# Kept positions looked up by rank, and the first two top-16 lists of an iteration placed anew

## What was changed

`code` and its table of candidates go. A kept position (0 to 52 in the list of candidates) is turned into a row and a column of the 16 x 16 square by two tables of 16, each looked up by a subtraction and an unsigned minimum. In every iteration from the second on, the list of tile 0 is made whole ahead of the token stage; the list of tile 1 is made in the steps that lie between the token stage's operations, from the similarities in another buffer (`sim_1`, the storage of `pt`), and ends in block 0; tiles 2 and 3 have their lists in blocks 1 and 2. Block 3 has none. `LATE` falls by two, and the numbers of tiles that ScalarE fills in a step change.

```diff
-LATE = TU + 1
+LATE = TU - 1
-ACT_LATER = (2, 2) + (STEPS - 2) // 2 * (4, 3)
+ACT_LATER = [(4, 4, 4, 4) + (STEPS - 4) // 2 * (3, 2), (2, 2) + (STEPS - 2) * (3,), (2, 2) + (STEPS - 2) * (3,),
+             (2, 2) + (STEPS - 2) // 2 * (3, 2)]
...
+BIAS_AT, BIAS_AT_FIRST, BIAS_AT_HEAD = 2, 0, 7
...
-KEYS_AT = {2: 1, 3: 2, 4: 1, 5: 2, 6: 2, 7: 2, 8: 2, 9: 2, 10: 2, 11: 1}
-KEYS_EXP, KEYS_TURN = 10, 12
-KEYS_AT_FIRST = {4: 2, 5: 2, 6: 2, 7: 2, 8: 2, 9: 1}
-KEYS_EXP_FIRST, KEYS_TURN_FIRST = 8, 10
+HEAD_AT = {0: 2, 1: 2, 2: 2, 3: 2, 4: 1}
+HEAD_EXP, HEAD_TURN = 4, 5
+KEYS_AT = {2: 1, 3: 1, 4: 1, 5: 1, 6: 1, 7: 2, 8: 2, 9: 2, 10: 1, 11: 1}
+KEYS_EXP, KEYS_TURN = 11, 12
...
+        def head_at(p, k, near, far):
+            return (4 * (p - 1) + 1, 1) if near and k == 0 else None
         def list_at(p, k, near, far):
-            if not near or (k == BLOCKS - 1 and not far):
-                return None
-            t = k if far else k + 1
-            return 4 * (p - 1) + t, t, t > 0
+            t = k + 1
+            return (4 * (p - 1) + t, t, True) if near and k and t < 4 else None
...
# TensorE, head of an iteration
                 if near:
-                    pe.wait_ge(s["xm_ready"], p)
-                    ...
-                    sims(4 * (p - 1), 0)
-                    if not far:
-                        turn_keys(4 * (p - 1))
+                    sims_0(p, far)
+                    sims_1(p)
                 if now:
-                    tok(p, near, units[0])
-                    prep(p, units[1], units[2])
+                    project(p)
+                if near:
+                    turn_keys(4 * (p - 1))
+                    pe.wait_ge(s["idx_ready"], 4 * (p - 1) + 1)
+                if now:
+                    tok(p, units[0])
+                    prep(p, near, units[1], units[2])
...
# VectorE, topk
-                pairs_of(cs, tv)
-                yield
-                cn.wait()
-                pairs_of(cc, code)
-                cn.link(V.tensor_copy(at_cand, con[0:HT, C_IOTA:C_IOTA + CAND]))
...
-                for hg in range(H // 2):
-                    yield
-                    cn.wait()
-                    kf = keyf[:, 2 * hg:2 * hg + 2, :].rearrange("p h m -> p (h m)")
-                    cn.step(V.tensor_tensor(eq3, kf.unsqueeze(2).to_broadcast([HT, 2 * TOP, CAND]),
-                                            at_cand.unsqueeze(1).to_broadcast([HT, 2 * TOP, CAND]), ALU.is_equal))
-                    cn.step(V.tensor_tensor(eq4, eq4, cc[:, 2 * hg:2 * hg + 2, :].unsqueeze(2)
-                                            .to_broadcast([HT, 2, TOP, CAND]), ALU.mult))
-                    cn.link(V.tensor_reduce(kf, eq3, AX.X, ALU.add))
+                for table in (rows, cols):
+                    yield
+                    cn.wait()
+                    cn.step(V.tensor_tensor(below, keyf[:, :, :].unsqueeze(3).to_broadcast([HT, H, TOP, TOP]),
+                                            table.unsqueeze(2).to_broadcast([HT, H, TOP, TOP]), ALU.subtract))
+                    cn.link(V.tensor_reduce(keyf[:, :, :].bitcast(U32), below.bitcast(U32), AX.X, ALU.min))
+                cn.wait()
+                cn.link(V.scalar_tensor_tensor(
+                    out=keyf[:, :, :], in0=keyf[:, :, :], scalar=-1.0, op0=ALU.mult, op1=ALU.add,
+                    in1=con[0:HT, C_HOFF:C_END].rearrange("p (h m) -> p h m", h=H)))
...
# VectorE, head of an iteration
                 if near:
-                    steps = topk(4 * (p - 1))
-                    if not far:
-                        for _ in steps:
-                            pass
-                        keys_turned(4 * (p - 1), 0)
+                    for _ in topk(4 * (p - 1), sim):
+                        pass
+                    keys_turned(4 * (p - 1), 0)
+                    steps = topk(4 * (p - 1) + 1, sim_1)
```

More of the change, by code:

```diff
@@ L90 @@
 C_BATCH = C_ROWS + 2 * BLOCKS
-C_IOTA = C_BATCH + 2
-C_HOFF = C_IOTA + CAND
+C_ROW = C_BATCH + 2
+C_COL = C_ROW + TOP
+C_HOFF = C_COL + TOP
 C_END = C_HOFF + H * TOP
@@ L111, in constants @@
         c[:, C_BATCH + b] = r // C == b
-    c[:, C_IOTA:C_IOTA + CAND] = np.arange(CAND)
-    c[:, C_HOFF:C_END] = np.repeat(np.arange(H) * NK * NK, TOP)
+    begins = [o for i0, n, m in TIES for o in range(sum(n_ * m_ for i_, n_, m_ in TIES if i_ < i0),
+                                                    sum(n_ * m_ for i_, n_, m_ in TIES if i_ <= i0), m)]
+    c[:, C_ROW:C_ROW + TOP] = np.array(begins) * NK * NK
+    c[:, C_COL:C_COL + TOP] = np.arange(TOP) * NK * NK
+    c[:, C_HOFF:C_END] = np.repeat(np.arange(H) * NK * NK, TOP) + NK * NK - 1
     return c
@@ L202, in build @@
         tv, ti = sb("tv", [HT, 2, H, TOP]), sb("ti", [HT, 2, H, TOP], U32)
-        code = sb("code", [HT, 2, H, TOP])
-        fv, fi = tv[:, 0, :, :], ti[:, 0, :, :]
-        ff, keyf = code[:, 0, :, :], code[:, 1, :, :]
+        fv, fi = tv[:, 0, :, :], sb("fi", [HT, H, TOP], U32)
+        ff, keyf = sb("ff", [HT, H, TOP]), sb("keyf", [HT, H, TOP])
         idx = sb("idx", [P, 4, HT], U32)
@@ L223, in build @@
         sim = e_keys[0:HT, 0:2 * H * NK]
+        sim_1 = pt[:, :, :].rearrange("p a n -> p (a n)")[:, 0:2 * H * NK]
         cs = e_keys[0:HT, 1024:1024 + H * CAND].rearrange("p (h c) -> p h c", h=H)
-        cc = psum[0:HT, 6, 0:H * CAND].rearrange("p (h c) -> p h c", h=H)
-        at_cand = psum[0:HT, 6, H * CAND:H * CAND + CAND]
+        rows = psum[0:HT, 6, 0:H * TOP].rearrange("p (h a) -> p h a", h=H)
+        cols = psum[0:HT, 6, H * TOP:2 * H * TOP].rearrange("p (h b) -> p h b", h=H)
         at_eq = sb("at_eq", [P, 2 * H * P])
@@ L331, in tile_at, with act_tiles @@
             return ((p - 2, k + 2) if far else None) if k < 2 else ((p - 1, k - 2) if near else None)
+        def head_at(p, k, near, far):
+            return (4 * (p - 1) + 1, 1) if near and k == 0 else None
         def list_at(p, k, near, far):
-            if not near or (k == BLOCKS - 1 and not far):
-                return None
-            t = k if far else k + 1
-            return 4 * (p - 1) + t, t, t > 0
-        def act_tiles(near):
-            return ACT_LATER if near else ACT_FIRST
+            t = k + 1
+            return (4 * (p - 1) + t, t, True) if near and k and t < 4 else None
+        def act_tiles(k, near):
+            return ACT_LATER[k] if near else ACT_FIRST
         def shared(p, k, near, j):
-            full, of = [sum(a < GR for a in tiles) for tiles in (ACT_FIRST, ACT_LATER)]
-            done = sum(a < GR for a in act_tiles(near)[:j + 1])
-            return (BLOCKS * full + (BLOCKS * (p - 1) + k) * of if near else k * full) + done
+            full, of = sum(a < GR for a in ACT_FIRST), [sum(a < GR for a in tiles) for tiles in ACT_LATER]
+            done = sum(a < GR for a in act_tiles(k, near)[:j + 1])
+            return (BLOCKS * full + (p - 1) * sum(of) + sum(of[:k]) if near else k * full) + done
         @block.sync
@@ L414, in _, with sims_0, sims_1 @@
             act.wait_ge(s["setup_done"], 1)
+            def sims_0(p):
+                act.wait_ge(s["topk_done"], 4 * (p - 1) + 1)
+                act.wait_ge(s["av_ready"], BLOCKS * p + 1)
+                copy_sims(4 * (p - 1))
+            def sims_1(p, far):
+                if far:
+                    act.wait_ge(s["y_read"], 4 * (p - 1) - 1)
+                copy_sims(4 * (p - 1) + 1, (1, 2), sim_1)
             def tok(p):
@@ L422, in tok, with copy_sims @@
                 nc.scalar.activation(small[0:HT, 4, 0:4], small[0:HT, 3, 0:4], ACT.Sqrt).then_inc(s["tok_sqrt"], 1)
-            def copy_sims(q):
+            def copy_sims(q, banks=(6, 7), to=sim):
                 act.wait_ge(s["sims_ready"], q + 1)
-                act.wait_ge(s["topk_done"], q + 1)
-                nc.scalar.copy(sim[:, 0:512], b6[0:HT, :])
-                nc.scalar.copy(sim[:, 512:1024], b7[0:HT, :]).then_inc(s["sims_read"], 1)
+                for i, bank in enumerate(banks):
+                    ins = nc.scalar.copy(to[:, 512 * i:512 * i + 512], psum[0:HT, bank, :])
+                ins.then_inc(s["sims_read"], 1)
             def exp_kept(q):
@@ L446, in blk @@
                 n, lst, tile = BLOCKS * p + k, list_at(p, k, near, far), tile_at(p, k, near, far)
+                head = head_at(p, k, near, far)
                 q, t, fresh = lst or (None, None, False)
@@ L450, in blk @@
                         act.wait_ge(s["quad_free"], n * STEPS + j + 1)
-                        for g in range(act_tiles(near)[j]):
+                        for g in range(act_tiles(k, near)[j]):
                             ins = nc.scalar.activation(d[:, j % RING, g, :].rearrange("p (h a b) -> p h a b", h=H, a=QA),
@@ L458, in blk @@
                             act.wait_ge(s["av_ready"], n + 1)
+                        act.wait_ge(s["topk_done"], q + 1)
                         copy_sims(q)
-                    if lst and j == (KEYS_EXP if fresh else KEYS_EXP_FIRST):
```

(137 more changed lines are left out.)

19 lines of the change are left out of this document (10 added, 9 removed).

## What the kernel has to compute

```python
# x: (16, 256, 64) float32; WIN = 9 leaves 248 tokens of each of 16 sequences
h = tok(x)                                    # windowed additive attention over 9 neighbours
h = h + attn(layernorm(h))                    # 8 heads, scores by the L1 distance of every pair of tokens
h = h + ffn(layernorm(h))

def ffn(x):                                   # product keys: 8 heads, 64 + 64 keys, table of 8 * 4096 rows
    q = (x @ Wq) * 64 ** -0.5                 # 8 heads of 64
    sim = einsum(x @ Wq_pk, pk_keys)          # (2, b, n, 8, 64)
    scores, idx = top_k(sim, 16)              # both halves
    index = idx[0][..., :, None] + 64 * idx[1][..., None, :]      # 16 x 16 candidates
    score = scores[0][..., :, None] + scores[1][..., None, :]
    final_scores, pk_idx = top_k(score.reshape(b, n, 8, 256), 16)
    ind = take_along_axis(index, pk_idx) + head * 4096
    w = softmax(final_scores)
    k = einsum(w, keys_table[ind]); v = einsum(w, values_table[ind])   # 128 gathered rows a token
    return causal_attention(q, k, v) @ Wo
```

## The kernel as it stood

| what | value |
|---|---|
| median of 3 runs | 5583.09 us (5574.23 to 5584.63) |
| the profiled execution, its span | 5581.72 us, 5579.9 us |
| GpSimd busy | 3777.9 us, 68% |
| PE busy, weight loads | 3688.0 us, 2414.4 us |
| ScalarE busy, VectorE busy | 3330.8 us, 3205.2 us |
| chain that ended last | POOL 45%, issue 18%, PE 16%, ACT 11%, DVE 9% |
| first `MAX8` of the first list, first gather | 408.51 us, 459.99 us |
| the matmuls of the token scores (L547), iterations 1 and 2 | start at 466.60 and 1042.07 us |
| last matmuls of the chain (L633) | start at 5569.84 us |

### Profiler output for the unedited kernel

How to read it: one execution, slowest core, us unless ns; L and a number is a source line. 1 busy time by engine, 2 the same in 40 slices (tenths; PEclk the granted TensorE clock), 3 DMA queues, 4 the chain that set the end, 5 groups by cost and what they waited for, 6 DMA issues and landing times.

```text
span 5579.9 us, 121575 instructions
## 1 busy us (share of the span) xinstructions
PE 3688.0 (66%) x49160; PEld 2414.4 (43%) x49160; DVE 3205.2 (57%) x9976; ACT 3330.8 (60%) x2902; POOL 3777.9 (68%) x3977
## 2 busy tenths in 40 slices
PE   5974777677766777677766777677767777323223
PEld 3553444444443444444444444444444444222213
DVE  5667663556656666556656666556655666334421
ACT  3654878487757777477747777477757777000000
POOL 0005776667777777777777777777777777777774
PEclk8986888788878888788878888788878888555555
DMA  1001111111121111211121111211121111111111
GB/s 28 2 11 36 54 54 44 51 45 53 55 63 53 54 54 55 62 55 54 54 62 54 54 54 55 62 54 54 54 63 54 54 54 55 53 54 53 53 53 36
DMA packets 141698, 282.13 MB, mean 51 GB/s; under 512 B 71952, under 2 KB 73104, under 8 KB 141104
## 3 DMA queue, kind: packets, MB, share of 16 engines
q0 software_dynamic: 127216, 260.96, 16.5%
q1 hardware_dynamic: 10880, 11.42, 0.7%
q10 hardware_dynamic: 3008, 1.61, 0.2%
HBM read 272.71 MB, written 1.02 MB: 49 GB/s over the span
## 4 chain that ended last, share of the span: by engine, by line
POOL 45%; issue 18%; PE 16%; ACT 11%; DVE 9%; DMA 1%; ACTq 0%; POOLq 0%; DVEq 0%; PEldq 0%
POOL g_rows L400 45%; ACT ring L452 10%; PE psum L652 8%; DVE at_eq L1028 1%; DVE at_eq L1026 1%; PE psum L739 1%; PE psum L744 1%; PE psum L659 1%; DVE code L1030 1%; PE psum L525 1%; DVE ring L1093 1%; PE psum L633 1%; PE psum L749 1%; DMA g_rows<-in_tables,idx 0%; PE psum L612 0%
## 5 line engine op out<-in xcount | busy, mean ns | idle before, releaser
L400 POOL DMA_INDIRECT g_rows<-in_tables,idx x3968 | 3773.8, 951 | 1748.8 <-issue 1202.3
L452 ACT ACTIVATE ring<-qp,nx1t 128x1984 f32<-128x1984 f32 x1580 | 2932.5, 1941 | 240.4 <-PE psum L652 144.1
L652 PE MATMUL psum<-ring,wpat 128*32 128x248 f32 x32768 | 2143.6, 422 | 813.9 <-ACT ring L452 556.6
L652 PEld LDWEIGHTS psum<-ring,wpat 128*32 128x32 f32 x32768 | 1136.1, 123 | 1721.2 <-ACT ring L452 602.0
L1093 DVE TENSOR_SCALAR ring<-qp,x1t 128x1984 f32<-128x1984 f32 x468 | 882.6, 1918 | 61.8 <-PE psum L652 52.3
L525 PE MATMUL psum<-g_rows,wz 128*32 128x128 f32 x7936 | 330.9, 312 | 650.6 <-DMA g_rows<-in_tables,idx 592.7
L440 ACT ACTIVATE sm<-psum,small 124x124 f32<-124x124 f32 (+1 forms) x256 | 103.9, 411 | 1017.5 <-DVE small L1057 999.9
L859 DVE COPY acc<-psum 128x128 f32<-128x128 f32 (+1 forms) x256 | 73.7, 288 | 960.7 <-PE psum L525 937.0
L525 PEld LDWEIGHTS psum<-g_rows,wz 128*32 128x32 f32 x7936 | 269.2, 125 | 715.2 <-issue 622.9
L866 DVE COPY kvt<-psum 128x128 f32<-128x128 f32 (+1 forms) x256 | 72.6, 283 | 616.4 <-PE psum L534 596.9
L982 DVE FIND_INDEX8 ti<-tv,e_keys 124x8 uint32<-124x64 f32 (+1 forms) x1536 | 295.5, 215 | 0.0
(11 more groups left out here) (171 smaller groups left out, 3591.6 us busy)
## 6 DMA issues: line engine op xcount, KB each, us to landing
g_rows<-in_tables,idx POOLq DMA_INDIRECT x3968
ring<-in_x SPq DMA_DIRECT2D x32, 279.0 KB
ring<-in_xT SPq DMA_DIRECT2D x8, 128.0 KB
out_h<-outb SPq DMA_DIRECT2D x32, 31.0 KB
g_rows<-in_wpkT POOLq DMA_DIRECT2D x2, 128.0 KB, 6.4
wqh<-in_wqvT ACTq DMA_DIRECT2D x2, 128.0 KB, 8.1
wvf<-in_wqvT ACTq DMA_DIRECT2D x2, 128.0 KB, 7.7
wqo<-in_wqT POOLq DMA_DIRECT2D x2, 128.0 KB, 7.4
```

What stands on the lines that cost most here:

```text
L400: nc.gpsimd.indirect_dma_start(g_rows[:, u % SLOTS, i, :], None, tables, bass.IndirectOffsetOnAxis(idx[:, t, at_tok:at_tok + 1], 0))\
L452: ins = nc.scalar.activation(d[:, j % RING, g, :].rearrange("p (h a b) -> p h a b", h=H, a=QA), qp[:, :, :, :].rearrange("p a h b -> p h a ...
L652: ins = mm(s_of(h, slice(32 * g, 32 * g + 32)), wpat[:, h, 15 - j:47 - j], d[:, j % RING, g, h * NW:h * NW + NW], start=(j == 0 and h % 2 ...
```

## A guess before measuring

GpSimd's gather stream was taken to bound the kernel: 227 units of 19.5 us from 1019, a tail of 50 and 20 us of slower stretches give about 5510. Forecast 5512 us, range 5475 to 5560.

## Timing with the edit

Run time went down by 1.4%.

The changed kernel takes 5499.35 us (median of 4, 5497.79 to 5503.61) against 5581.61 us for the kernel before, run beside it: ratio 0.9856, 95% interval 0.9839 to 0.9873. The profiled spans are 5496.0 and 5579.9 us, 83.9 us apart.

The account below looks back on a forecast made before the run.

Parts of the forecast that it names:

- the gathers set the end: GpSimd's 3968 gathers, about 1.25 us each, set the end; VectorE or ScalarE work counts only where it shortens GpSimd's waits.
- The first gather 18 us earlier: Start of the gather stream: a list shrinks by 14 us and a few more, so it starts near 442, not 460.
- unit 29 waits for unit 25: Head of iteration 2: the slot comes at 1019 us, GpSimd is ready at 1007 and loses about 12.
- a gain in the blocks: Before iteration 2's head: some 35 us from blocks in which ScalarE makes 177 tiles instead of 212.
- a loss by the whole list in the head: Iteration 2's head: about 32 us lost because tile 0's whole list now stands ahead of the slot.
- 227 units of 19.5 us from 1019: The gather stream after unit 29's wait: 227 units of 16 tokens, 19.5 us each, starting at 1019 us.
- a tail of 50: End of the kernel: the tail of the last tile takes some 50 us.
- 20 us of slower stretches: Gather stream from 1019 us on: 20 us added for slower stretches, beside the units and the tail.
- the waits of 95 fall to some 40: GpSimd's waits after the first gather: 95 us before the change, some 40 after it.
- No later iteration gains: Iterations after the head of iteration 2: no gain, since the gathers there already run without a pause.
- The strongest way to a slower kernel: List at the head: holes of 88 us against 78 of lead could stall six iterations 15 us each, about 5600; slower 0.08.

## Review

### Why the prediction was right, and which of its terms was off

The main cause, stated outright: the kernel's end is GpSimd's stream of 3968 gathers at about 1.256 us each. The changed kernel starts it 15 us earlier and lets it pause 12 us in all instead of 95; nothing else got shorter, and a stream 7 us longer and a tail 7 us longer took back 14 us.

- *That the gathers set the end, and that freed engine time counts only where it moves the first gather or removes a pause.* Right. With 25 us of additions put on VectorE at the end of block 0 of six iterations the waits moved from 12.0 to 13.8 us and the time stayed within its interval (8 us more by the ratios, of 151 us of load); with the same load in the head of those iterations the kernel took 1.0% longer.
- *The first gather 18 us earlier, from a shorter list.* 15 us. The first list, made whole, went from 50 us (first `MAX8` to the index write, 408.5 to 458.7) to 35 us (408.4 to 443.7).
- *GpSimd may be four units of 16 tokens ahead of TensorE, so unit 29 waits for unit 25 in iteration 2's head, at 1019 us, and loses 12 us.* It lost 10.8, and this closeness is in part luck: GpSimd was ready at 1015 us and not at 1007, and it went on at 1025.5 and not at 1019. The parts of the second time were a gain in the blocks (35 said, 30 found: 519.7 to 490.1 us from the token scores to the last consumed unit) and a loss by the whole list in the head (32 said, 29 found: a gap of 83 instead of 54 us between two units).
- *The gain in the blocks comes from ScalarE's smaller share of the tiles.* Only half right. With the share put back in the changed kernel the stretch took 519.4 us again, but with the old lookup put back it took 515.4 as well. The new lookup alone, in the kernel before, brought it to 504.0, and with the two earlier units taken out of the changed kernel it took 469.1. The blocks wait for ScalarE, for VectorE's lists and, with 25 units in them, for gathers.
- *227 units of 19.5 us from 1019, a tail of 50, and 20 us of slower stretches; the waits of 95 fall to some 40.* This is the term that was mis-sized. The 20 us were counted twice: in the kernel before, start, stream at 1.253 us a gather, waits and tail already made 5577 of the 5580 us, so that mean held the slower stretches. From 1025.5 the rest of the stream took 4415 us, 1.256 a gather, where the 227 units had been put at 4426 and the 20 us came on top; no further pause was worth a microsecond, and the waits fell to 12 and not to 40. Against that the stream went on 6.5 us later than said and the tail was 55.5 us: after the last unit 14 us of tile 2's work are left instead of 7, as the run with the two earlier units taken out shows (tail 49.5). The terms as written add to 5515 (5512 was the forecast) and the measured ones to the span of 5496, a time of 5499 us: inside the range, 13 us under the forecast.
- *No later iteration gains.* Nearly: before, six later waits of 1.3 to 3.3 us for a list are gone as well, 11 us. The 25.3 us pause for tile 0's list in iteration 2 went because that list is now ready at 1019 instead of 1164 us; the forecast took it within its total and did not name it.
- *The strongest way to a slower kernel: the hole that the list at the head tears between units, 88 us in two pieces against a lead of 78, could stall six iterations.* The hole is there, 33 and 53 us (from 1549.8 to 1635.3), and no pause came of it. The comparison had the lead the wrong way round: GpSimd stops at a hole when it is far ahead, and here it was not ahead at all, as TensorE took each unit when its rows landed. With one more slot coming free between the two pieces, it had five units, 80 gathers or 103 us, to issue before it wanted the one at the head. That left 14 us, and the danger is near: with the old, 15 us longer lookup in the new places the kernel took 1.1% more than before the change, with 12 to 19 us of pause in each of six later iterations; with ScalarE's old share of tiles it paused 5 to 7 us in each of five and took 0.86% more than the changed kernel.

Which part took away which pause can be read from the runs. The one of 18.5 us in iteration 1 is down to 6.0 with the new lookup alone. The one of 27.9 us in iteration 2's head stays with the new lookup alone (28.4) and comes back when the two earlier units are taken out (30.8), so it is these units that made it 10.8. The one of 25.3 us for tile 0's list stays with the lists in their old places (21.5) and is in no run with them in the new ones.

The parts are not additive. The new lookup alone, in the old places, took 43 us off the kernel before, so more than half of the gain needs nothing else. Taken out of the changed kernel it costs 144 us (the difference of the ratios, 0.0258, times 5582); the new split taken out costs 48 us, and the two earlier units some 10 us, which its interval does not tell from none. What the new split does in the kernel before, and what the places of the lists are worth with the new lookup, the new split and the old `LATE` held fixed, was not tried.

### What to carry to other kernels

When one engine issues a stream that sets the end, write down when it starts, each pause, and the rate; the sum is the kernel, and a mean taken over the whole stream already holds its slow stretches, so they must not be added again. Work of another engine counts only at the pauses: before moving work to a place, read the lead there, from the slot's release to the first instruction that needs it (14 us here), because the same 25 us cost 0.14%, within the interval, in one place and 1% in another. A change of several parts can be a loss with one of them missing: the whole list at the head pays once the list is short, and with the long one it cost 1.1%.

### What the runs showed of the hardware

The gather stream hardly slowed beside additions on VectorE. During 25.1 us of them back to back, with two SBUF inputs of 128x1024 (both the same tile), put at the end of block 0 (timeline of VectorE, then of GpSimd), the first gather took 1.96 us and the others kept their 0.95 us and their cadence of 1.26 us:

```profile
1167.51 25.12 DVE L1206 TENSOR_TENSOR at_eq<-wc 128x1024 f32<-128x1024 f32 x20
```

```profile
1166.34 0.94 POOL L413 DMA_INDIRECT g_rows<-in_tables,idx  x1 [0.30 <-issue]
1167.59 1.96 POOL L413 DMA_INDIRECT g_rows<-in_tables,idx  x1 [0.30 <-issue]
1169.85 0.95 POOL L413 DMA_INDIRECT g_rows<-in_tables,idx  x1 [0.30 <-issue]
1171.10 0.96 POOL L413 DMA_INDIRECT g_rows<-in_tables,idx  x1 [0.30 <-issue]
```

The Trainium skill, "SBUF — State Buffer", section "SBUF: two separate sides", says that an instruction of VectorE with two SBUF inputs locks the port pair that it shares with GpSimd, but only against a GpSimd instruction that reads SBUF. No run here shows such a lock for the gathers beyond their first: in the six stretches the first one took 0.95 to 1.96 us, so that twenty such instructions cost the stream some one microsecond at most.

VectorE's tile of 128x1984 has two speeds. Its line in the changed kernel, for iteration 0 and then for the rest (count: duration in ns, least/median/most, first and last start us, forms):

```profile
L1124 DVE TENSOR_SCALAR ring<-qp,x1t x160: 1243/1248/1256, 71.0 to 374.9; 128x1984 f32<-128x1984 f32 x160
...
L1124 DVE TENSOR_SCALAR ring<-qp,x1t x553: 2252/2269/2281, 510.5 to 4670.4; 128x1984 f32<-128x1984 f32 x185
```

In iteration 0 the output is written in order and the input read across; from iteration 1 on it is the reverse, and that is the likely cause, though no run swaps the pattern alone. The gathers beside it are not the cause: in the kernel before, three of these tiles started within GpSimd's pause of 18.5 us (877.5 to 896) and took 2.27 us too. The mean of the group rose from 1918 to 2040 ns only because the 245 tiles that VectorE took over are of the second kind. A tile moved from ScalarE (1941 ns) costs VectorE 2.27 us, which the mean of the page before hides.
